# Another order at the end of Mamba's scans, and a first feed-forward bias that TensorE adds

## What was changed

In Mamba, the decay rows get a fourth buffer, and GpSimd no longer waits for TensorE before it writes the last one. The transposed tokens are copied from PSUM once instead of twice, and their rounded copy is made from that copy by one instruction. The head of the next pass goes earlier in the lists of TensorE and ScalarE, the first two convolutions of the next pass stand between scans, and the first two taps on VectorE stand ahead of the last two skip additions.

In the feed-forward, the first bias no longer is added by VectorE. At the start GpSimd splits it in three bfloat16 parts, which go to DRAM and come back as nine rows (three times three). The reciprocal of each token's scale is split in three parts too, transposed by TensorE, and one matmul of nine rows adds their product into the sum of the first product, for each half of it. Gelu then reads PSUM with the token's scale. The second product of a tile comes one step later, the scales of the tokens are made in two groups (4 tiles and 12), GpSimd adds the second bias tile by tile, and the loop over steps is written out.

```diff
+                def bias_parts():
+                    pool.wait_ge(in_b1, 16)
+                    pool.tensor_copy(b1_part[:, 0, :], b1[:]).then_inc(b1_ok, 1)
+                    pool.wait_ge(b1_ok, 1)
...
         las = sb("las", [P, 2, 2, MH])
-        r_ = sb("m_r", [P, 3, MH * L])
+        r_ = sb("m_r", [P, 4, MH * L])
...
                     pool.memset(rowsel[:, j, j:j + 1], 1.0).then_inc(one_ok, 1)
 
                 def tokens_low(u):
-                    pool.wait_ge(xrT_ok, 2 * DC * (u + 1))
+                    pool.wait_ge(xhigh_ok, u + 1)
                     low_part(pool, xrTs[:, 1], xrT[:], xrTs[:, 0]).then_inc(xlow_ok, 1)
...
                     for q in range(2):
                         for part in range(2):
-                            if q == 1 and part == 1:
-                                pool.wait_ge(m_ps, 2 * u + 1)
                             pool.tensor_tensor(
-                                r_[:, (2 * q + part) % 3, :].bitcast(F32R).rearrange("p (h t) -> p h t", h=MH),
+                                r_[:, 2 * q + part, :].bitcast(F32R).rearrange("p (h t) -> p h t", h=MH),
                                 las[:, part, q, :].unsqueeze(2).broadcast_to((P, MH, L)),
                                 sh.upto[:, :].unsqueeze(1).broadcast_to((P, MH, L)), ALU.mult).then_inc(r_ok, 1)
                     for q in range(2):
...
                         if g + 2 < MG:
                             group_weights(u, g + 2)
                         gate(u, g)
-                        if g == 4 and more:
+                        if g == 3 and more:
                             tokens_low(u + 1)
                 passes(body)(pool)
...
                     for c in range(DC):
 
-                        for x in (xrT[:, c, :], xrTs[:, 0, c, :].bitcast(F32R)):
-                            act.activation(x.rearrange("p (n q) -> p q n", q=2),
-                                           pA[:, c * W2:(c + 1) * W2].rearrange("p (q n) -> p q n", q=2), ACT.Copy,
-                                           scale=norm_w[:, c:c + 1]).then_inc(xrT_ok, 1)
+                        act.activation(xrT[:, c, :].rearrange("p (n q) -> p q n", q=2),
+                                       pA[:, c * W2:(c + 1) * W2].rearrange("p (q n) -> p q n", q=2), ACT.Copy,
+                                       scale=norm_w[:, c:c + 1]).then_inc(xrT_ok, 1)
+
+                def tokens_high(u):
+                    act.wait_ge(xrT_ok, DC * (u + 1))
+                    wait(act, z_ps, MG * u)
+                    act.activation(xrTs[:, 0].bitcast(F32R), xrT[:], ACT.Copy).then_inc(xhigh_ok, 1)
 
                 def dt_exp(u):
...
                         if k >= 5:
                             square(u, k - 5)
+                        if k == 6 and more:
+                            tokens_t(u + 1)
                     silu(u, AHEAD + 6)
                     silu_z(u, 7)
+                    if more:
+                        tokens_high(u + 1)
                     x_t(u, 5)
                     silu(u, AHEAD + 7)
+                    x_t(u, 6)
                     square(u, 3)
                     if more:
-                        tokens_t(u + 1)
-                    x_t(u, 6)
+                        tap0(u + 1, 0)
+                    x_t(u, 7)
                     square(u, 4)
-                    x_t(u, 7)
+                    if more:
+                        tap0(u + 1, 1)
                     square(u, 5)
                     if more:
-                        tap0(u + 1, 0)
                         dt_exp(u + 1)
-                        tap0(u + 1, 1)
                     square(u, 6)
+                    if more:
+                        tap0(u + 1, 2)
                     square(u, 7)
-                    if more:
-                        tap0(u + 1, 2)
                     sums_copy(u)
                     gate_sqrt(u)
                     if more:
                         tap0(u + 1, 3)
                 gate_weights(0)
                 tokens_t(0)
+                tokens_high(0)
                 gate_weights(1)
                 dt_exp(0)
...
                         taps(u, AHEAD + k)
                         skip_add(u, k - 4)
                         group_weights(u, k - 2)
+                    if more:
+                        dt_raw(u + 1)
                     skip_add(u, 4)
                     group_weights(u, 6)
                     skip_add(u, 5)
                     group_weights(u, 7)
                     if more:
-                        dt_raw(u + 1)
+                        taps(u + 1, 0)
                     skip_add(u, 6)
                     if more:
-                        taps(u + 1, 0)
+                        taps(u + 1, 1)
                     skip_add(u, 7)
                     if more:
-                        taps(u + 1, 1)
                         dt_series(u + 1)
                     gate_norm(u)
...
                         col = (2 * pair(s) + i) * P
                         for n, (wp, xp) in enumerate(PASSES):
                             w = sh.w_low if wp else sh.w_high
+                            if s == 0 and i == 0 and n == 0:
+                                pe.wait_ge(xhigh_ok, u + 1)
                             if s == 0 and i == 0 and xp == 1:
                                 pe.wait_ge(xlow_ok, u + 1)
...
                         pe.wait_ge(acc_ok, ACC + 2 * MG * u + 2 * i + 2)
                     elif i < 2:
-                        pe.wait_ge(xt_ok, MG * (u + 1))
+                        pe.wait_ge(xt_ok, MG * u + MG - 1 + i)
                     else:
                         pe.wait_ge(yadd_ok, FREE + 2 * MG * (u + 1))
...
                     for k in range(4, MG):
                         conv(u, AHEAD + k)
                         x_t(u, k - 3)
+                        if k == 5 and more:
+                            head_t(u + 1)
+                        if k == 7 and more:
+                            head_dt(u + 1)
                         gate(u, k - 1)
                         scan(u, k - 4)
+                    gate(u, 7)
                     x_t(u, 5)
                     scan(u, 4)
-                    gate(u, 7)
-                    if more:
-                        head_t(u + 1)
                     x_t(u, 6)
+                    if more:
+                        conv(u + 1, 0)
                     scan(u, 5)
-                    if more:
-                        head_dt(u + 1)
-                        conv(u + 1, 0)
                     x_t(u, 7)
+                    if more:
+                        conv(u + 1, 1)
                     scan(u, 6)
-                    if more:
-                        conv(u + 1, 1)
+                    out(u, 0, 0)
                     scan(u, 7)
-                    out(u, 0, 0)
                     out(u, 0, 1)
                     out(u, 0, 2)
                     if more:
                         conv(u + 1, 2)
+                    out(u, 0, 3)
                     sums(u, more)
-                    out(u, 0, 3)
+                    if more:
+                        conv(u + 1, 3)
                     sums_t(u)
-                    if more:
-                        conv(u + 1, 3)
                     for i in range(NS):
...
             def _(pool):
                 pool.wait_ge(in_b2, 16)
-                for i in range(4):
-                    n = NT // 4
-                    x = sh.x[:, i * n:(i + 1) * n, :]
-                    pool.tensor_tensor(xb[:, i * n:(i + 1) * n, :], x, b2[:, :].unsqueeze(1).broadcast_to((P, n, D)),
-                                       ALU.add).then_inc(xb_ok, 1)
+                pool.wait_ge(xk1_ok, 2)
+                for t in range(NT):
+                    pool.tensor_tensor(xb[:, t, :], sh.x[:, t, :], b2[:, :], ALU.add).then_inc(pool_ok, 1)
...
+                act.wait_ge(sd_ok, 1)
+                act.activation(so2[:, :], sd[:, :], ACT.Gelu)
+
+                def rows(n):
+
+                    act.wait_ge(r9_ps, n + 1)
+                    act.activation(r9T[:, n * 512:(n + 1) * 512], pR[0:K9, :], ACT.Copy).then_inc(r9_ok, 1)
 
                 def step(t, b):
                     if exists(t):
-                        act.wait_ge(h1_ok, t + 1)
+                        act.wait_ge(h_ps, t + 1)
                         wait(act, q2a_ok, t - 1)
-                        act.activation(ge[:, b, :], h1[:, b, :], ACT.Gelu).then_inc(ge_ok, 1)
+                        act.activation(ge[:, b, :], p1[:, :], ACT.Gelu, scale=so1[:, t:t + 1]).then_inc(ge_ok, 1)
+                    if exists(t - 3):
+                        act.wait_ge(q2T_ps, t - 2)
+                        wait(act, y_ps, t - 3)
+                        act.activation(q2T[:, :, :].rearrange("p j n -> p (j n)"), pT2[:, :], ACT.Copy,
+                                       bias=-ROUND).then_inc(q2T_ok, 1)
+                    if exists(t + 2):
+                        act.wait_ge(q1T_ps, t + 3)
```

(193 more changed lines are left out.)

97 lines of the change are left out of this document (43 added, 54 removed).

## What the kernel has to compute

```python
def _mamba_layer(hidden_states, ...):          # 32 heads of 64, 8 groups, state of 64
    x = _rmsnorm(hidden_states, norm_w)
    proj = jnp.einsum('bsd,de->bse', x, in_proj_w)
    z, xBC, dt_raw = ...                       # split of proj: 2048, 3072, 32 columns
    xc = jax.lax.conv_general_dilated(xc, conv_w[:, None, :], ...) + conv_b   # 4 taps, each channel alone
    xBC = _silu(jnp.swapaxes(xc, 1, 2))
    dt = jax.nn.softplus(dt_raw + dt_bias)
    dA = jnp.exp(dt * -jnp.exp(A_log))
    # scan over 32 steps: h = dA h + dt x B;  y = h C
    y = y + D * xs
    g = y * _silu(z)
    g = g * rsqrt(mean of g^2 in each group + EPS) * gate_norm_w
    return residual + jnp.einsum('bsd,de->bse', g, out_proj_w)

def bitlinear(x, W, b):                        # QB = 127
    w_scale = jnp.clip(jnp.mean(jnp.abs(W)), EPS, None)
    Wq = jnp.clip(jnp.round(W / w_scale), -1.0, 1.0) * w_scale
    x_scale = jnp.clip(jnp.max(jnp.abs(x), axis=-1, keepdims=True), EPS, None)
    xq = jnp.clip(jnp.round(x * (QB / x_scale)), -QB - 1.0, QB) * (x_scale / QB)
    return jnp.einsum('bnd,hd->bnh', xq, Wq) + b
h = jax.nn.gelu(bitlinear(x, W1, b1), approximate=False)   # 1024 wide
return bitlinear(h, W2, b2)
```

## The kernel as it stood

| what | value |
|---|---|
| median time (3 runs, 1175.79 to 1178.7) | 1176.39 us |
| the profiled execution: its time, its span | 1176.82 us, 1175.1 us |
| busy, share of the span: TensorE, VectorE, ScalarE, GpSimd | 88%, 75%, 57%, 49% |
| granted TensorE clock, mean | 0.959 |
| `head_dt` (L1604), first matmul of the first pass and of the last | 511.7 us, 983.0 us |
| one tap of the convolution on VectorE (L1349), mean of 576 | 459 ns |
| the feed-forward's first instruction in the chain | 1075.19 us |
| the feed-forward's largest absolute value of all tiles at once (L1807) | 4.43 us |
| the feed-forward's q1T copy on ScalarE (L1789), mean of 16 | 376 ns |

### Profiler output for the unedited kernel

One profiled execution on the slowest core, in us unless ns is written; L12 is line 12 of the kernel. 1 busy time (PEld: TensorE's weight loads), 2 busy tenths in 40 slices (PEclk: granted clock), 3 DMA queues, 4 the chain that ended last, 5 costly groups with the idle time before them and its releaser, 6 DMA issues. The chain is left out here.

```text
span 1175.1 us, 32228 instructions
## 1 busy us (share of the span) xinstructions
PE 1031.6 (88%) x11609; PEld 899.8 (77%) x11612; DVE 884.5 (75%) x2283; ACT 669.8 (57%) x1553; POOL 580.5 (49%) x696
## 2 busy tenths in 40 slices
PE   5799999999999999848898999988899998884565
PEld 4588888888888888648788887878888787873354
DVE  6767777676777777678796886978688696866897
ACT  5465655555656666437656475655647565550576
POOL 4766666666666777633444344344434434451100
PEclk9899999999999999969998999999999999997699
DMA  6111111111221220010000000000000000001001
GB/s 226 62 39 38 40 42 37 36 37 54 80 67 50 78 71 31 2 72 1 2 1 0 0 0 0 0 0 0 0 0 0 0 0 0 1 2 59 9 28 36
DMA packets 32828, 35.30 MB, mean 30 GB/s; under 512 B 13776, under 2 KB 22416, under 8 KB 32528
## 3 DMA queue, kind: packets, MB, share of 16 engines
q1 hardware_dynamic: 32784, 34.73, 9.9%
HBM read 31.57 MB, written 3.15 MB: 30 GB/s over the span
## 5 line engine op out<-in xcount | busy, mean ns | idle before, releaser
L1349 DVE SCALAR_TENSOR_TENSOR xc<-m_pC,conv_w,xc 128x248 f32<-128x248 f32 (+2 forms) x576 | 223.8, 459 | 25.1 <-ACT xc L1156 24.5
L666 ACT ACTIVATE prob<-a_pS,nmax 128x257 f32<-128x257 f32 x256 | 119.5, 473 | 176.5 <-DVE nmax L713 158.9
L1156 ACT ACTIVATE xc<-m_pC,conv_b,conv_w 128x256 f32<-128x256 f32 x192 | 98.0, 563 | 130.2 <-PE m_pC L1480 130.2
L1480 PE MATMUL m_pC<-m_xrTs,w_high 128*128 128x256 f32 x768 | 151.8, 302 | 10.9 <-DVE xc L1349 10.9
L1480 PEld LDWEIGHTS m_pC<-m_xrTs,w_high 128*128 128x128 f32 x768 | 118.6, 199 | 17.3 <-DVE xc L1349 13.0
L65 POOL TENSOR_TENSOR kT<-kT_in,kT 128x257 fp32r<-128x257 f32 x128 | 88.6, 693 | 70.3 <-ACT kT L654 70.0
L1118 POOL TENSOR_TENSOR m_r<-las,upto 128x1024 fp32r<-128x1024 f32 x32 | 60.6, 1913 | 121.6 <-PE m_pT L1502 67.9
L1110 POOL TENSOR_TENSOR sz<-xc,sz 128x512 f32<-128x512 f32 x64 | 85.2, 1330 | 67.2 <-DVE xc L1372 67.2
L713 DVE TENSOR_REDUCE nmax<-a_pS 128x2 f32<-128x514 f32 x128 | 88.6, 692 | 38.9 <-PE a_pS L873 37.8
L65 POOL TENSOR_TENSOR ctxT<-ctxT_in,ctxT 128x512 fp32r<-128x512 f32 x64 | 75.9, 1186 | 74.7 <-DVE ctxT L60 74.7
L847 PE MATMUL a_pX<-ctxT,wk 128*128 128x258 f32 x768 | 109.3, 292 | 0.0
(11 more groups left out here) (219 smaller groups left out, 2339.1 us busy)
## 6 DMA issues: line engine op xcount, KB each, us to landing
ctx_rows<-in_ctx SPq DMA_DIRECT2D x64, 256.0 KB, 2.7
w_stage<-in_in_w SPq DMA_DIRECT2D x8, 388.0 KB, 3.3
x_all<-in_x SPq DMA_DIRECT2D x4, 512.0 KB, 5.3
w<-in_w SPq DMA_DIRECT2D x2, 1024.0 KB, 9.3
w_out<-in_out_w SPq DMA_DIRECT2D x4, 512.0 KB, 3.8
sz<-in_in_w SPq DMA_DIRECT2D x2, 1024.0 KB, 5.9
out<-f_y SPq DMA_DIRECT2D x16, 128.0 KB, 1.7
w1T_dram<-w1T SPq DMA_DIRECT2D x1, 512.0 KB, 2.6
```

Of the source, the lines that this page charges most:

```text
L666: act.activation(prob[:, i, g, 0:S], pS[:, half, 0:S], ACT.Exp, bias=nmax[:, i, c, half:half + 1], accum_out=rsum[:, i, g:g + 1]).then_inc ...
L1156: act.activation(conv_out(j), pC[s % 2][:, i * W2:(i + 1) * W2], ACT.Identity, bias=conv_b[:, j:j + 1], scale=conv_w[:, j, TAPS - 1:TAPS]) ...
L1349: ins = stt(out, new, conv_w[:, j, TAPS - 1 - k:TAPS - k], out, ALU.mult, ALU.add)
L1480: ins = pe.matmul(pC[s % 2][:, i * W2:(i + 1) * W2], w[:, c, col:col + P].bitcast(F32R), xrTs[:, xp, c, :].bitcast(F32R), start=(n == 0 an ...
```

## Forecast, written ahead of the run

VectorE was taken to pace the feed-forward and TensorE to be busiest in the scans, 67 us a pass. 1176 less 11 for the feed-forward and 12 for the scans' and smaller waits gave 1153 us, range 1138 to 1167.

## On the chip

Change in run time: -2.4%.

Across the runs taken together the kernel took 1150.37 us (median of 4, 1146.56 to 1152.33) against 1177.55 before (median of 4): ratio 0.976, 95% interval 0.9731 to 0.9788, 27.2 us less. The profiled execution took 1146.56 us with a span of 1144.8, and is the quickest of the four.

The account below looks back on a forecast made before the run.

Parts of the forecast that it names:

- the feed-forward gives about 11 us: Feed-forward: a tile falls from 4.2 to 3.6 to 3.8 us, 7 to 10 us over 16 tiles, plus 3 from earlier start.
- the next limit: Feed-forward without VectorE's h1: ScalarE then sets the pace at 3.6 us a tile, with TensorE near that too.
- the second group of scales: Feed-forward start: its 12 tiles hold VectorE about 9 us after the first tile's earlier start, so only 3 us counted.
- the scans' waits give 12 us: Mamba scans: TensorE's waits over seven passes, 9.8 us for transposed tokens and 10.0 for skip additions, partly filled; 12 with smaller waits.
- the fourth decay buffer frees GpSimd but little that TensorE waits for: Mamba scans: the extra decay buffer relieves GpSimd but removes little TensorE waiting; no separate size given.
- convolutions between the scans fill part of the waits for the transposed tokens and the skip additions: Mamba scans: with the earlier head and one ScalarE copy less, they fill part of both waits, within the 12 us.
- The forecast's strongest way to a slower kernel: End of pass: taps delay last scans 2.7 us, 19 in seven passes; feed-forward gives only 9: 1186 us. Slower: 0.04.

## Looking back

### Why the sum came out right and its terms did not

The main cause of the measured gain is the early head: the next pass's transposes, step sizes and token copies stand earlier in the engines' lists, with one PSUM copy of the tokens instead of two. The kernel before with this part of the change alone took 1152.73 us against 1176.75, 24.0 of the 27 us. TensorE's wait at the head had been 11.4 us in seven passes; the rest is what stood behind it: the scans' wait for the skip additions shrank from 8.1 to 2.8 us and their wait for the transposed inputs (3.1) went (all of TensorE's waits in 531 to 990 us from 44.1 to 26.4), and in that stretch the granted clock no longer fell. Over the whole of Mamba, 26.1 us shorter, TensorE's idle time went from 54.2 to 35.1 us, and the same 5,598 matmuls kept it busy 480.4 us where it was 487.4, at a mean granted clock of 0.99 where it was 0.97. In the pass looked at before the change it was 0.72 and 0.71 for the 6 us after the stop, a part of them at 1.2 GHz. The Trainium skill, "TensorE: Matmul & The Clock Gate", section "HAM oscillation — how this bites in real kernels", tells the same of a kernel whose DMA waits between bursts of matmuls throttle the engine each time; the traces here agree for a wait on another engine, with 6 of 17 stretches of Mamba below a granted clock of 1.00 before, and none with the early head alone.

Point by point. The time, 1153 us forecast and 1150.37 measured, lay well inside the range, by luck: a term that was too large and one that was too small made up for each other.

- That the feed-forward gives about 11 us: mis-sized. With the old feed-forward put back, the kernel took 1153.21 us, 2.8 more; by the traces it is 4.5. VectorE did set the pace before, at 4.2 us a tile, and a tile takes 3.68 us now, where 3.6 to 3.8 was forecast; but TensorE sets that pace (busy 35.00 us of the 35 from 1092 on) and not ScalarE (32.64), which the forecast named as the next limit. Gelu from PSUM costs 1111 ns where it cost 1055 from SBUF. The first product came 9.5 us into the stage where it was 18.9, and the second group of scales holds VectorE 9.4 us (1057.66 to 1067.05) where 9 was forecast. What was not counted is the way into the new pace. Tiles 2 to 6 came up to 7.5 us apart, at a granted clock of 0.67 in 1069 to 1092 us, and three of the gaps hold a stop of 1.72 us, since ScalarE's list has the copy of the transposed bias rows, which come last from TensorE, ahead of a Gelu that was ready. With those copies one place later the kernel took 1141.0 us.
- That the scans' waits give 12 us: mis-sized. Mamba became 23.8 us shorter. The 9.8 us that the forecast took for seven passes' wait for the transposed tokens were those of six; seven have 11.4. It counted the waits themselves and left out what follows a wait: the early head alone gave 26.1 us in Mamba, more than all the waits counted. The fourth buffer and the order at the end of a pass, the next two points, then nearly cancel.
- That the fourth decay buffer frees GpSimd but little that TensorE waits for: failed. With three buffers the changed kernel took 1164.61 us, 14.2 more. TensorE's direct wait for GpSimd's rows is only 5.0 us in seven passes, but ScalarE's list behind it is late too, and the group products wait 8 to 9 us for its silu. Other waits shrink in return: in Mamba TensorE's idle time grew by 7.1 us, and the same matmuls kept it busy 7.2 us longer, with the granted clock below 1.00 in 4 of 17 stretches instead of 1.
- That convolutions between the scans fill part of the waits for the transposed tokens and the skip additions: failed. With the old tail (the old order at the end of a pass) and the rest of the change the kernel took 1139.59 us, 10.8 less. The early head by itself brings the scans' wait for the skip additions from 8.1 to 2.8 us. The woven order then adds more than it takes: the output products' wait for the accumulation is 15.2 us with it and 6.8 without.
- The forecast's strongest way to a slower kernel was that the taps set ahead of the last two skip additions hold up the last scans. It named the right place, the end of the pass, and a wrong road: in 531 to 990 us the scans no longer wait for the skip additions, and the output products wait for the accumulation, in part because the transposes of the group sums come late. With these alone moved ahead of the last convolution that wait fell from 15.2 to 8.4 us and the kernel took 1146.35 us, 4.0 less, with intervals that overlap.

The parts, by Mamba's length: early head 26.1 us less (541.6 to 515.5), fourth buffer then 11.2 less (to 504.3), woven tail then 13.5 more (to 517.8; the same lists took 516.0 and 516.2 in two other traces). Of the woven tail's cost 8.6 us are idle time of TensorE (27.6 to 36.2). What makes up the rest, and which of the convolutions, taps or squares it is, isn't settled. Not tried either: the order of the early head without its single PSUM copy, and the two quickest variants, the old tail and the later copies of the bias rows, in one kernel.

### What to carry to other kernels

On engines that run fixed lists, a wait's price is not its own length: look at what stands behind it in the waiting engine's list, and at the granted clock in the windows right after it. A copy that serves a later step should not stand ahead of an instruction that the next step needs; an "issue" stop in the chain is worth a look at the other engines at that moment. When several reorderings go in together, undo each by itself, since one of them may be paying for another.

### What the runs showed of the hardware that was not expected

The feed-forward of one and the same program part took 95.2 to 98.8 us in four runs, and its mean granted clock was 0.82 in the shortest of them and 0.79 in the other three. In windows of 3 us the clock is 0.50 from 9 to 30 us into the stage in all four. It then rises and falls again in the steps that hold the 1.72 us stops of TensorE, where ScalarE copies transposed bias rows ahead of a ready Gelu; from 39 us on it stays at 1.00 in the shortest, from 48 or 51 us on in the others. Without the stops, in the run with the copies of the bias rows behind the Gelu, it went to 1.00 once, 30 us into the stage, and the feed-forward took 89.5 us. At the low clock (0.54 in 1076 to 1078.5 us of that run) TensorE's eight transposes of a tile took 1.90 us, at the full one (1.00 around 1082) 0.87.
